# A depthwise 3x3 convolution in quarter-array tiles, with a partition-swapped copy of the image

**Profiler page.** One profiled execution on the slowest core, in us unless ns is written; L12 is line 12 of the kernel. 1 busy time (PEld: TensorE's weight loads), 2 busy tenths in 40 slices (PEclk: granted clock), 3 DMA queues, 4 the chain that ended last, 5 costly groups with the idle time before them and its releaser, 6 DMA issues.

```text
span 768.1 us, 12975 instructions; the slowest of 8 cores (750.6 to 768.1 us)
## 1 busy us (share of the span) xinstructions
PE 662.4 (86%) x5423; PEld 339.4 (44%) x5423; DVE 525.2 (68%) x811; ACT 435.4 (57%) x531; POOL 246.4 (32%) x158
## 2 busy tenths in 40 slices
PE   0337889899999999999987978989899999999994
PEld 0316847363223444444434773755333444444441
DVE  3889575483459898978559785627679898942222
ACT  1466432221237897778865942212346898769774
POOL 2333020223045768430210412112354768430000
PEclk9966999998569999999998999999999999999998
DMA  8701000031440200022236110004360000003322
GB/s 250 251 0 56 3 1 4 1 108 57 142 134 1 110 0 1 2 109 110 90 130 220 55 58 2 3 2 166 116 213 1 1 0 1 1 0 110 111 111 109
DMA packets 17101, 54.49 MB, mean 71 GB/s; under 512 B 2794, under 2 KB 2834, under 8 KB 15634
## 3 DMA queue, kind: packets, MB, share of 16 engines
q1 hardware_dynamic: 16464, 53.50, 20.4%
q10 hardware_dynamic: 578, 0.15, 0.1%
HBM read 35.82 MB, written 17.83 MB: 70 GB/s over the span
## 4 chain that ended last, share of the span: by engine, by line
PE 40%; DVE 32%; issue 11%; ACT 10%; DMA 4%; POOL 2%; DVEq 0%; ACTq 0%; POOLq 0%
PE banks L1266 14%; DVE banks L899 9%; PE banks L1245 8%; PE banks L1164 4%; DVE feat L940 4%; PE banks L1211 3%; PE banks L1223 2%; PE banks L1222 2%; PE banks L1199 2%; DVE bn_s L753 2%; PE banks L1180 2%; DVE work L821 2%; DVE small L814 2%; DMA pad<-x 2%; DVE small L804 2%
## 5 line engine op out<-in xcount | busy, mean ns | idle before, releaser
L1245 PE MATMUL banks<-pad,diag 128*128 128x512 f16 x864 | 194.3, 383 | 7.5 <-ACT work L585 7.4
L899 DVE SCALAR_TENSOR_TENSOR banks<-feat,taps,banks 128x1008 f32<-128x1008 f32 (+3 forms) x144 | 181.0, 1265 | 13.0 <-PE banks L1245 9.6
L1266 PE MATMUL banks<-pix,w 128*128 128x512 f16 x768 | 170.3, 383 | 0.0
L1245 PEld LDWEIGHTS banks<-pad,diag 128*128 128x128 f16 x864 | 82.7, 98 | 112.1 <-ACT work L585 10.6
L1266 PEld LDWEIGHTS banks<-pix,w 128*128 128x128 f16 x768 | 75.5, 99 | 89.6 <-issue 3.0
L489 POOL TENSOR_TENSOR pix<-work,pix 128x1024 f16<-128x1024 f32 x32 | 68.3, 2134 | 53.7 <-ACT pix L593 53.4
L468 POOL TENSOR_TENSOR pad<-feat,pad 128x1024 f16<-128x1024 f32 x32 | 67.2, 2109 | 28.5 <-ACT pad L572 27.5
L435 POOL TENSOR_TENSOR att<-work,att 128x512 f16<-128x512 f32 x24 | 27.8, 1156 | 135.0 <-ACT att L642 135.0
L601 ACT ACTIVATE att<-banks,c,i 128x512 f32<-128x512 f32 x64 | 49.0, 773 | 35.2 <-PE banks L1266 20.2
L1164 PE MATMUL banks<-b_hl,feat 128*128 128x64 f16 x1728 | 63.7, 193 | 1.1 <-DVE b_hl L844 0.7
L1164 PEld LDWEIGHTS banks<-b_hl,feat 128*128 128x128 f16 x1728 | 60.1, 98 | 3.2 <-DVE b_hl L844 2.7
(11 more groups left out here) (166 smaller groups left out, 932.5 us busy)
## 6 DMA issues: line engine op xcount, KB each, us to landing
stage<-x SPq DMA_DIRECT2D x32, 512.0 KB, 4.7
y<-feat SPq DMA_DIRECT2D x64, 256.0 KB, 2.6
pad<-x SPq DMA_DIRECT2D x3, 2048.0 KB, 8.7
stage<-x SPq DMA_DIRECT2D x2, 2048.0 KB, 8.4
stage<-x SPq DMA_DIRECT2D x2, 1024.0 KB, 9.0
att<-x SPq DMA_DIRECT2D x1, 2048.0 KB, 19.9
feat<-x SPq DMA_DIRECT2D x1, 2048.0 KB, 21.1
pix<-L_conv_pw_w SPq DMA_DIRECT2D x1, 1024.0 KB, 15.2
```

Of the source, the lines that this page charges most:

```text
L899: dve.scalar_tensor_tensor(acc, plane[:, top + dy:end + dy, left + dx:right + dx], taps[:, t, k:k + 1], acc, ALU.mult, ALU.add).then_inc(t ...
L1245: ins = mm(o, diag[:, t % 2, ws, k, :], img16[:, xs, r:r + ROWS // 2, k % 3:k % 3 + WW], start=(k == 0 and ws + xs == 0), stop=(k == PE_TA ...
L1266: ins = mm(pw_ps[n], w16[:, t, ws, u * P:(u + 1) * P], hid[:, j, t, hs, :], start=(t == 0 and ws + hs == 0), stop=(t == T - 1 and ws == 1))
```

**Starting point.**

- time, median of 3 runs: 766.33 us (763.63 to 769.77)
- the profiled execution, its slowest core's span: 768.1 us (8 cores: 750.6 to 768.1)
- PE busy: 662.4 us (86%)
- DVE busy: 525.2 us (68%)
- ACT busy: 435.4 us (57%)
- POOL busy: 246.4 us (32%)
- chain that ended last: PE 40%, DVE 32%, issue 11%, ACT 10%, DMA 4%
- depthwise matmuls, first and last start: 221.6 and 674.1 us, in two stages

**Reference program.**

```python
x = x + L0(gn(x))      # 3 rounds of attention against 64 bases, then bases @ attention (1x1 products)
x = x + L1(gn(x))
def L1(x):             # x: (16, 512, 64, 64) float32
    h = conv(x, dw_w, padding=1, feature_group_count=512)      # depthwise 3x3
    h = prune(relu(bn1(h + dw_b)), 4.0)    # a channel whose maximum is under the threshold becomes 0
    h = conv(h, pw_w)                      # pointwise 512 -> 512
    return prune(relu(bn2(h + pw_b)), 0.001)
```

**Modification.** Six taps of each chunk go to TensorE and three to VectorE. Every tap product is four matmuls of 64 rows by 64 columns, one for each quarter of the array; the diagonal is 64 wide. The output of channels 0 to 63 in one half chunk and of channels 64 to 127 in the other come from `img16` in place; the two other quarters need the channels on the opposite row half, and read `swap`, in which two DMAs have exchanged the partition halves of the band. There are three such buffers, in the space of an attention array that is free by then. The taps' scales are exchanged once by DMA, too. The load of the next image's first tile is issued behind the eleventh band's copies, and TensorE waits for the copy and for the image of the whole chunk at its start.

```diff
-PE_TAPS = (4, 4, 5)
-LAST_TAPS = 5
+PE_TAPS = (6,)
+LAST_TAPS = 6
 LAST_CHUNKS = 4
+SWAP_SLOTS = 3
...
+    HR = ROWS // 2
+    H = P // 2
...
+        SWAP = 2 * (HR + 2) * PW
+        swap = att16[:, 0:SWAP_SLOTS * SWAP].rearrange("p (k s h w) -> p k s h w", k=SWAP_SLOTS, s=2, w=PW)
...
-        diag = sb("diag", [P, 2, 2, MAX_TAPS, P], F16)
+        diag = sb("diag", [P, 2, 2, MAX_TAPS, 2, H], F16)
...
+            def swap_rows(b, n):
+                t, j = n // NR, n % NR
+                sp.wait_ge(img_ok, nth(img_ok, b, t * NR + min(j + 2, NR)))
+                if n >= SWAP_SLOTS:
+                    sp.wait_ge(dwp_ok, nth(dwp_ok, b, n - SWAP_SLOTS + 1))
+                k, r = n % SWAP_SLOTS, j * ROWS
+                sp.dma_start(swap[0:H, k], img16[H:P, :, r + HR:r + ROWS + 2, :]).then_inc(sw_in[k], 16)
+                sp.dma_start(swap[H:P, k], img16[0:H, :, r:r + HR + 2, :]).then_inc(sw_in[k], 16)
...
+                for n in range(T * NR):
+                    swap_rows(b, n)
+                    if not last and n == 10:
+                        sp.wait_ge(x1_ok, nth(x1_ok, b, T * NC))
+                        load_x(b + 1, 0)
+
                 if not last:
-                    sp.wait_ge(x1_ok, nth(x1_ok, b, T * NC))
-                    load_x(b + 1, 0)
                     sp.wait_ge(dwp_ok, nth(dwp_ok, b, T * NR))
                     load_x(b + 1, 1)
...
                     for s in range(2):
-                        ins = pool.tensor_tensor(diag[:, t % 2, s], ident[:].unsqueeze(1).to_broadcast([P, MAX_TAPS, P]),
-                                                 taps_hl[:, s, t, 0:MAX_TAPS].unsqueeze(2).to_broadcast([P, MAX_TAPS, P]),
-                                                 ALU.mult)
+                        for w in range(2):
+                            ins = pool.tensor_tensor(diag[:, t % 2, s, :, w, :],
+                                                     fold[:, 0:H].unsqueeze(1).to_broadcast([P, MAX_TAPS, H]),
+                                                     taps_hl[:, s, t, w, 0:MAX_TAPS].unsqueeze(2).to_broadcast([P, MAX_TAPS, H]),
+                                                     ALU.mult)
...
-                    c = PRE + 2 * n + i // 2
-                    if i in (1, 3) and c - i // 2 + 1 < T * NC:
+                    c = PRE + 2 * n + i - 1
+                    if i in (1, 2) and c < T * NC:
                         add_x(b, c // NC, c % NC)
...
-                for h in range(2):
-                    if n > 0 and PRE + 2 * (n - 1) + h < T * NC:
-                        recon(b, PRE + 2 * (n - 1) + h)
-
-                    pe.wait_ge(img_ok, nth(img_ok, b, t * NR + min(j + 1 + h, NR)))
-                    o = banks[:, 2 * (n % 3) + h, :].rearrange("p (h w) -> p h w", w=WW)
-                    for k in range(PE_TAPS_OF[n]):
-                        r = j * ROWS + h * ROWS // 2 + k // 3
-                        for ws, xs in halves_of_tap:
-                            ins = mm(o, diag[:, t % 2, ws, k, :], img16[:, xs, r:r + ROWS // 2, k % 3:k % 3 + WW],
-                                     start=(k == 0 and ws + xs == 0), stop=(k == PE_TAPS_OF[n] - 1 and ws == 1))
+                taps_here, k_sw = PE_TAPS_OF[n], n % SWAP_SLOTS
+                out = [banks[:, 2 * (n % 3) + h, :].rearrange("p (h w) -> p h w", w=WW) for h in range(2)]
+                for k in range(taps_here):
+                    if k in (0, taps_here // 2):
+                        h = int(k > 0)
+                        if n > 0 and PRE + 2 * (n - 1) + h < T * NC:
+                            recon(b, PRE + 2 * (n - 1) + h)
+                    if k == 0:
+                        pe.wait_ge(img_ok, nth(img_ok, b, t * NR + min(j + 2, NR)))
+                        pe.wait_ge(sw_in[k_sw], 32 * swap_use(b, n))
+                    dy, dx = k // 3, k % 3
+                    r = j * ROWS + dy
+                    for ws, xs in halves_of_tap:
+                        first, end = k == 0 and ws + xs == 0, k == taps_here - 1 and ws == 1
+                        mm(out[1][0:H], diag[0:H, t % 2, ws, k, 0, :], img16[0:H, xs, r + HR:r + ROWS, dx:dx + WW],
+                           start=first, stop=end)
+                        mm(out[1][H:P], diag[0:H, t % 2, ws, k, 1, :], swap[0:H, k_sw, xs, dy:dy + HR, dx:dx + WW],
+                           start=first, stop=end)
+                        mm(out[0][0:H], diag[H:P, t % 2, ws, k, 1, :], swap[H:P, k_sw, xs, dy:dy + HR, dx:dx + WW],
+                           start=first, stop=end)
+                        ins = mm(out[0][H:P], diag[H:P, t % 2, ws, k, 0, :], img16[H:P, xs, r:r + HR, dx:dx + WW],
+                                 start=first, stop=end)
                 ins.then_inc(dwp_ok, 1)
```

More of the change, by code:

```diff
@@ L81, in conv_preact_block, with swap_use @@
     MAX_TAPS = max(PE_TAPS_OF)
+    def swap_use(b, n):
+        per = [len(range(k, T * NR, SWAP_SLOTS)) for k in range(SWAP_SLOTS)]
+        return b * per[n % SWAP_SLOTS] + n // SWAP_SLOTS + 1
     PRE = 3 * NC
@@ L151, in conv_preact_block @@
         res = att
+        SWAP = 2 * (HR + 2) * PW
+        swap = att16[:, 0:SWAP_SLOTS * SWAP].rearrange("p (k s h w) -> p k s h w", k=SWAP_SLOTS, s=2, w=PW)
         w16 = sb("w16", [P, T, 2, C], F16)
-        diag = sb("diag", [P, 2, 2, MAX_TAPS, P], F16)
-        diag32 = diag[:].rearrange("p a s b c -> p (a s b c)").bitcast(F32)
+        diag = sb("diag", [P, 2, 2, MAX_TAPS, 2, H], F16)
+        diag32 = diag[:].rearrange("p a s b w c -> p (a s b w c)").bitcast(F32)
         upd = diag32[:, 0:C]
@@ L209, in conv_preact_block @@
         taps16 = sb("taps16", [P, T, 9], F16)
-        taps_hl = sb("taps_hl", [P, 2, T, 9], F32)
+        taps_hl = sb("taps_hl", [P, 2, T, 2, 9], F32)
         c1 = sb("c1", [P, T], F32)
@@ L318, in conv_preact_block @@
         diag_ok = sem("diag_ok", T)
+        tsw_in = sem("tsw_in", 1, 32)
+        sw_in = [ctx.enter_context(nc.semaphore(f"sw_in{i}")) for i in range(SWAP_SLOTS)]
         nrm_ok = sem("nrm_ok", T * NR)
@@ L404, in _ @@
                 sp.dma_start(staged(0, t), xv[0, t]).then_inc(x_in[t], 16)
+            sp.wait_ge(taps_ok, 3)
+            sp.dma_start(taps_hl[0:H, :, :, 1, :], taps_hl[H:P, :, :, 0, :]).then_inc(tsw_in, 16)
+            sp.dma_start(taps_hl[H:P, :, :, 1, :], taps_hl[0:H, :, :, 0, :]).then_inc(tsw_in, 16)
             sp.wait_ge(setup_v, SETUP_W)
@@ L457, in diagonals @@
                         pool.wait_ge(dwp_ok, nth(dwp_ok, b, (t - 1) * NR))
+                    if t == 0 and b == 0:
+                        pool.wait_ge(tsw_in, 32)
                     for s in range(2):
-                        ins = pool.tensor_tensor(diag[:, t % 2, s], ident[:].unsqueeze(1).to_broadcast([P, MAX_TAPS, P]),
-                                                 taps_hl[:, s, t, 0:MAX_TAPS].unsqueeze(2).to_broadcast([P, MAX_TAPS, P]),
-                                                 ALU.mult)
+                        for w in range(2):
[3 more added lines that the diff above has]
+                                                     ALU.mult)
                     ins.then_inc(diag_ok, 1)
@@ L1133, in _ @@
             dve.wait_ge(taps_ok, 2)
-            dve.tensor_copy(taps_hl[:, 0], taps16[:])
-            dve.tensor_tensor(taps_hl[:, 1], taps[:], taps16[:], ALU.subtract).then_inc(taps_ok, 1)
+            dve.tensor_copy(taps_hl[:, 0, :, 0, :], taps16[:])
+            dve.tensor_tensor(taps_hl[:, 1, :, 0, :], taps[:], taps16[:], ALU.subtract).then_inc(taps_ok, 1)
             dve.tensor_tensor(c1[:], prm[:, DWB, :], prm[:, B1, :], ALU.add)
```

**Predicted.** ScalarE was to bound the depthwise stage: 11 us gained an image less 2 us of copy waits, 9 an image, 18 in all, so 766.3 - 18 = 748 us; range 730 to 778 for 8 in 10.

**Effect.** The kernel now needs 2.2% more time.

The changed kernel takes 785.89 us (median of 4, 777.06 to 790.55) where the kernel before takes 765.86 (median of 4); the ratio is 1.0216, 95% interval 1.0145 to 1.0287. It is slower, by 1.4 to 2.9%.

The account below looks back on a forecast made before the run.

Parts of the forecast that it names:

- Four quarter-array tiles cost TensorE 71 us an image if they keep a pair's pace: Depthwise stages: 288 groups of four quarter-array matmuls replace 432 full matmuls, taking TensorE from 99 to 71 us an image.
- a pair's pace: Half-array matmuls in the earlier trace, run in pairs on the two column halves, advance at 0.247 us a pair.
- The strongest way to the other side: Depthwise groups: weight loads serialize, 0.44 us a group; TensorE 127 us an image, kernel about 815; slower by over 1%: 0.17.
- VectorE falls from 91 to 61 us an image: Depthwise stages: VectorE's taps drop from 72 to 48 an image at 1.265 us each, 91 to 61 us.
- The copy costs 2 us of short waits an image at the starts of the later channel tiles: Starts of the three later channel tiles: copies land a few us after GpSimd's low half; TensorE waits 2 us an image.
- The 2 MB load in front of the last copies: Near an image's end, a 2 MB load sits once in front of the last copies; no separate cost given.
- ScalarE becomes the limit: Depthwise stage: ScalarE's untouched 79.4 us plus the head waiting for statistics sets the limit; most TensorE and VectorE savings are off-path.
- the 11 that were summed: Gain per image: about 0.3 us in each of 12 chunks, about 1.8 in each of the last four, before copy waits.

**Why the prediction was wrong.**

It forecast 748 us, faster, by moving the limit of the depthwise stage from TensorE to ScalarE; measured were 785.9 us, 2.2% slower by the ratio.

**The main cause of the outcome.** In the changed kernel TensorE can't start an image's depthwise stage before two SBUF-to-SBUF copies of 165 KB have landed, and those run into the 2 MB of loads of x for the last channel tile, when the DMA engines are 0.92 busy. The head of the stage, from the first recon to the first depthwise matmul, grew from 24.4 to 35.9 and 35.5 us, twice a kernel, 22.6 us in all on core 3 and alike on the others. In the first head TensorE stood idle for 11.4 us, and it was at half its clock after it. With the three first bands' copies issued ahead of the loads and nothing else changed, this span is 27.4 us and the ratio to the kernel before is 1.002 instead of 1.022.

**Four quarter-array tiles cost TensorE 71 us an image if they keep a pair's pace: right, and the chip did better.** A group of four 64x64 matmuls follows the one before it at 0.217 us. One full matmul takes 0.219 us in the depthwise stage of the kernel before, not the 0.229 that the forecast took from another stage. So 288 groups need 62 us where 432 full ones need 95, not 99. The Trainium skill, "TensorEngine Tiling (Array Packing)", section Key Properties, says that tiles work independently and that their weight loads and matmuls can go in parallel; the trace agrees, with four starts within 0.02 us. The strongest way to the other side, weight loads that follow one another at 0.44 us a group, did not happen. (Its price was added up wrongly too: 28 us more in each of two images give 822 us, not 815.)

**VectorE falls from 91 to 61 us an image: right.** 48 taps at 1.259 us are 60.

**The copy costs 2 us of short waits an image at the starts of the later channel tiles: this is the step that failed.** It left out the first tile, where there is no earlier work to hide the copy behind, and it took the copy's landing as a few us without asking what else the DMA engines do then; the loads of x, 512 KB each, were on the page of the kernel before. The heads cost 11 to 12 us an image, and with the first three bands' copies issued ahead of those loads 3. The later copies were under-priced too. With the first copies ahead of the loads and the next image's load behind the last copy, the ratio to the kernel before is 0.993; without any copies, in a kernel that sums the wrong channels, it is 0.970, some 18 us less. In the second image of core 3 that is 8.7 us of stage (from the first to the last depthwise matmul) and 2.9 us of head.

**The 2 MB load in front of the last copies, named but given no price of its own: the place was right, its price was not.** It sat in front of the next band's copies, and ScalarE then waited 5.6 us (core 7). With this load moved behind all copies and nothing else changed, the first image's stage fell from 103.8 to 99.4 us (core 3); the whole kernel's gain of under 2 us is not clear of its noise.

**ScalarE becomes the limit, so that only about 11 us an image are gained: right in kind, and shown only in part.** In the changed kernel itself the copies held the stage at 104 and 101 us. Without copies it is 91.5 us instead of 105.6, and ScalarE is busy for 95% of the stretch from its first chunk to its last; so without copies the relief of TensorE and VectorE was worth 14 us an image, a little more than the 11 that were summed. Taking 13.2 us of work from ScalarE, by cutting its pass for the maximum check to 16 columns in place of all, then shortened that stretch by only 5.9 us, so another limit stands close behind. ScalarE then waited 14.9 us for statistics and TensorE 7.1 us for GpSimd's low halves; which of those two sets the last limit was not tried.

The sum in the end: heads +22.6 us, stages -6.7 us on core 3, against a forecast of -18 for both. The kernel without copies took 739.1 us, ratio 0.970, on the same chip where the kernel before took 761.2: the gain that was forecast was there, and the copies took it and more.

One question was left: whether the first copy was late through the order in its queue or through busy engines. It was both, and the engines weigh more. The sync queue issued it at 211.5 us, when VectorE had made place for the last load, and it then took 7.7 us to land in the median; issued ahead of the loads, it left at 206.7 us and took 2.8. With the first copies on ScalarE's own DMA queue instead, issued 4.5 us earlier, they still took 8.7 us to land, and the head was 33.4 us where issuing them ahead of the loads gave 27.4. The Trainium skill, "DMA: Bandwidth & Descriptors", section Issuing engines are not separate DMA queues, says that DMAs of all issuing engines run on the same 16 DMA engines and interleave; the trace agrees.

**What to carry to other kernels.**

A copy that feeds the next stage is priced at the place where that stage starts, with nothing yet to hide it behind: look at the DMA share in that very stretch, and issue the copy ahead of loads that are needed later (another queue gave 2.5 us here where the order gave 8.5). When two of three nearly equally busy engines are relieved, the gain ends at the third one's busy time or before it; read it from the stretch before adding work to reach it. Compare kernels by the lengths between two landmarks on one core, because spans of different cores can differ by as much as the effect (750.6 to 768.1 us in the kernel before).

**What the runs showed of the hardware.**

- Four 64x64 float16 matmuls of 512 columns, one on each quarter of the array, with a weight load each, advance at 0.217 us a group at full clock, where one full 128x128 matmul advances at 0.219; the four starts fall within 0.02 us. The spacing at a switch between full and quarter tiles inside a chunk was about 0.3 us.
- An SBUF-to-SBUF copy of 165 KB across the partition halves landed in 2.9 us in the median of the whole changed kernel, in 2.8 us when issued ahead of 2 MB of loads, and in 7.7 us (sync queue) and 8.7 us (ScalarE's queue) beside them.
- An idle stretch of 11.4 us on TensorE was followed by groups at 0.42 us instead of 0.217: the granted clock had gone to half. It was so after a wait of 3.0 us too: with the copies ahead of the loads, TensorE's last matmul before the stage starts at 206.9 us, and the first six groups, from 210.3 us, are as slow.
- The granted clock can also stay at half while TensorE works: on core 0 of the kernel before it was 0.50 from 190 to 222 us, with TensorE busy for 99% of that time, and the head took 37.7 us instead of 24.4.
